# A three-tile ring of PSUM banks in a mixture-of-experts layer, with a LayerNorm moved to ScalarE and the VectorE LayerNorms in another instruction form

**Profile.** The page is one execution under the profiler, slowest core; times in us unless marked ns, Lnnn a source line. Parts: engine busy times, 40 slices in busy tenths (PEclk is TensorE's granted clock), DMA queues, the critical chain, the costliest instruction groups (busy, mean ns, idle before and its releaser), DMA issues.

```text
span 1197.2 us, 18752 instructions
## 1 busy us (share of the span) xinstructions
PE 894.4 (75%) x6874; PEld 538.9 (45%) x6874; DVE 649.3 (54%) x1989; ACT 449.4 (38%) x762; POOL 342.8 (29%) x445
## 2 busy tenths in 40 slices
PE   4788888786772398998887655664268899988984
PEld 2344444475551266777776322221124444444442
DVE  3545564452768465766756455453155666665542
ACT  2555665532241164431111222122114555555552
POOL 2011123324536243444533223223111212112111
PEclk8888998898885598988977667667659999999987
DMA  9100000123210000000000000000122221212200
GB/s 354 41 1 1 1 11 14 41 78 89 58 40 20 3 1 1 1 1 1 2 1 1 0 0 1 0 1 9 54 90 72 77 66 49 76 62 78 77 11 18
DMA packets 41173, 44.91 MB, mean 38 GB/s; under 512 B 3412, under 2 KB 34260, under 8 KB 40660
## 3 DMA queue, kind: packets, MB, share of 16 engines
q1 hardware_dynamic: 38168, 39.09, 9.9%
q0 software_dynamic: 2048, 4.20, 1.1%
q10 hardware_dynamic: 864, 0.39, 0.1%
HBM read 26.76 MB, written 16.52 MB: 36 GB/s over the span
## 4 chain that ended last, share of the span: by engine, by line
PE 51%; DVE 24%; POOL 8%; issue 6%; ACT 4%; DMA 3%; SPq 2%; POOLq 0%; DVEq 0%; ACTq 0%
PE BANK L1976 4%; DVE xn L175 4%; PE BANK L1980 3%; PE BANK L195 3%; PE BANK L2317 3%; PE BANK L287 3%; PE BANK L2293 2%; PE BANK L2299 2%; PE BANK L2275 2%; PE BANK L1641 2%; DVE shared L2426 2%; SPq L2221 2%; PE BANK L2281 2%; DVE arena L2008 2%; DVE arena L361 2%
## 5 line engine op out<-in xcount | busy, mean ns | idle before, releaser
L2426 DVE TENSOR_REDUCE shared<-BANK 128x6 f32<-128x768 f32 x128 | 121.9, 954 | 108.4 <-PE BANK L2281 108.3
L339 ACT ACTIVATE shared<-BANK 128x1024 f32<-128x1024 f32 x128 | 125.2, 1025 | 91.2 <-PE BANK L270 90.9
L2545 ACT ACTIVATE z_mem<-BANK 128x768 f32<-128x768 f32 x128 | 103.2, 809 | 98.4 <-PE BANK L2299 97.1
L2008 DVE SCALAR_TENSOR_TENSOR arena<-BANK,arena 128x128 f32<-128x128 f32 x96 | 28.9, 345 | 89.7 <-ACT arena L2045 89.7
L1976 PE MATMUL BANK<-e_M,xT 128*128 128x512 f32 x64 | 55.5, 966 | 28.9 <-DVE tmp L2008 21.7
L2275 PE MATMUL BANK<-W 128*128 128x256 bf16 x256 | 55.1, 301 | 29.1 <-issue 22.7
L287 PE MATMUL BANK<-shared,arena 128*32 128x256 f32 x1024 | 76.0, 419 | 0.2 <-ACT shared L339 0.2
L2045 ACT ACTIVATE arena<-BANK,arena 128x128 f32<-128x128 f32 x128 | 36.5, 377 | 83.2 <-PE BANK L1980 83.2
L175 DVE TENSOR_SCALAR xn<-X,mv,rstd 128x128 f32<-128x128 f32 x96 | 60.7, 695 | 2.8 <-POOL rstd L168 2.8
L2293 PE MATMUL BANK<-W 128*128 128x256 bf16 x256 | 51.7, 285 | 8.6 <-DVE tmp L2416 6.8
L270 PE MATMUL BANK<-arena 32*128 32x256 bf16 x512 | 49.6, 288 | 10.1 <-ACT shared L339 7.2
(11 more groups left out here) (314 smaller groups left out, 1963.3 us busy)
## 6 DMA issues: line engine op xcount, KB each, us to landing
z_dramq<-arena SPq DMA_DIRECT2D x16, 192.0 KB, 2.4
z_dramk<-arena SPq DMA_DIRECT2D x16, 192.0 KB, 2.6
arena<-z_dramq SPq DMA_DIRECT2D x32, 96.0 KB
arena<-z_dramk SPq DMA_DIRECT2D x32, 96.0 KB
f_in<-f_none SPq DMA_DIRECT2D x2, 1472.0 KB, 23.4
arena<-f_in SPq DMA_DIRECT2D x10, 256.0 KB, 3.0
f_out<-arena SPq DMA_DIRECT2D x10, 256.0 KB, 2.4
W<-w_dram SPq DMA_DIRECT2D x1, 2291.5 KB, 11.5
```

The costliest lines, as they stand in the source:

```text
L339: act.activation(a_w[n % RING_W].rearrange("p r k s -> p (r k s)"), BANK[:, 2 * (n % 2):2 * (n % 2) + 2, :].rearrange("p b s -> p (b s)"), ...
L2426: dve.tensor_reduce(z_mx[S % 2][:, d, :, :], BANK[:, k:k + 2, 0:P + SEQ].rearrange("p r (m c) -> p r m c", m=3), AX.X, ALU.max).then_inc(z ...
L2545: act.activation(z_e[:, n % RING_E, :, :], BANK[:, k:k + 2, 0:P + SEQ], ACT.Exp).then_inc(z_exp, 1)
```

**Starting point.**

| what | value |
|---|---|
| median of 3 runs | 1208.09 us (1205.91 to 1208.35) |
| the profiled execution's own time, and its span | 1199.2 us, 1197.2 us |
| busy: PE, DVE, ACT, POOL | 894.4 (75%), 649.3 (54%), 449.4 (38%), 342.8 (29%) |
| L2_ffn, 659 to 829 us: busy PE, DVE, ACT, POOL | 104.7, 79.9, 41.0, 44.7 us |
| granted PE clock in 680 to 760 us (inside L2_ffn) | 0.67, PE busy 49.1 of 80 us |
| granted PE clock in 420 to 600 us | 0.90, PE busy 159.8 of 180 us |
| granted PE clock in 830 to 1197 us (L3_both) | 0.87, PE busy 285.2 of 367 us |

**Reference program.**

```python
probs = jax.nn.softmax(xf @ Wr, axis=-1)
topk_p, topk_i = jax.lax.top_k(probs, 2)
mask = topk_i[:, :, None] == jnp.arange(e_cnt)[None, None, :]
for e in range(8):
    hmix = hmix + jnp.where(mask[:, :, e][:, :, None], (xf @ Wi[e])[:, None, :], 0.0)
for e in range(8):
    o = o + jnp.where(mask[:, :, e][:, :, None], einsum('tkh,hd->tkd', hmix, Wo[e]), 0.0)
out = jnp.sum(o * topk_p[:, :, None], axis=1)
```

**Patch.** In L2_ffn: transposes always use bank 0 and logits bank 1, and the expert products go round three pairs of banks (2/3, 4/5, 6/7), tile by tile, so that tile n waits for tile n - 3. The sums are taken per tile, four chained instructions in a row, where before the chains of two tiles alternated. The normalization of units 2 to 7 is an ACTIVATE on ScalarE (`x * rstd + shift`, with shift = -mean * rstd made by two more small GpSimd operations). The small router operations are grouped otherwise. Everywhere else, the LayerNorms that stay on VectorE change from `tensor_scalar` to `scalar_tensor_tensor`, whose second operand is rstd broadcast along the tile, so that two operands are tensors in SBUF. A zero column of L1_ffn is written by ScalarE in place of VectorE.

```diff
+        def n_root(pool, n):
+            p = n % 2
+            pool.wait_ge(ln_mom, n + 1)
+            pool.tensor_tensor(shift[p][:, :], mv[p][:, :, 0], minus[:, :], ALU.mult)
+            pool.tensor_tensor(rstd[p][:, :], mv[p][:, :, 1], eps[:, :], ALU.add).then_inc(ln_eps, 1)
+            pool.wait_ge(ln_eps, n + 1)
+            pool.tensor_tensor(rstd[p][:, :], rstd[p][:, :], half[:, :], ALU.pow).then_inc(ln_pow, 1)
...
+            pool.tensor_tensor(shift[p][:, :], shift[p][:, :], rstd[p][:, :], ALU.mult).then_inc(ln_rstd, 1)
+        def n_normal_act(act, n):
...
+                last = act.activation(xn[p][:, t, :], X[:, u * TU + t, :], ACT.Identity, bias=shift[p][:, t:t + 1],
+                                      scale=rstd[p][:, t:t + 1])
...
         def n_normal(dve, n):
-                last = dve.tensor_scalar(xn[p][:, t, :], X[:, u * TU + t, :], mv[p][:, t, 0:1], rstd[p][:, t:t + 1],
-                                         ALU.subtract, ALU.mult)
+                last = dve.scalar_tensor_tensor(xn[p][:, t, :], X[:, u * TU + t, :], mv[p][:, t, 0:1],
+                                        rstd[p][:, t:t + 1].broadcast_to([P, C]), ALU.subtract, ALU.mult)
...
             def e_turn_pe(pe, u):
-                if u >= 2:
-                    pe.wait_ge(e_part, 16 * (u - 1))
+                n = UNITS * e_l + u
+                pe.wait_ge(ln_norm, n + 1)
+                if u:
+                    pe.wait_ge(ln_T, n)
                 else:
-                    pe.wait_ge(h_tmp, UNITS - 1 + u)
-                n_turn(pe, UNITS * e_l + u)
+                    pe.wait_ge(h_tmp, UNITS - 1)
+                for t in range(TU):
+                    last = pe.transpose(BANK[:, 0, t * P:(t + 1) * P], xn[u % 2][:, t, :], w("ident"))
...
                 def experts(u, t):
-                    if t == 0:
-                        pe.wait_ge(e_wtd, u + 1)
-                    if j or u >= 2:
-                        before = 16 * u if j else 16 * (u - 2) + 8
-                        pe.wait_ge(e_part, before + 6 + i + 1)
-                    pe.matmul(PS[p][a][:, :], xT[p][:, t * P:(t + 1) * P], e_M[:, 0:4, :],
+                    p, n = u % 2, TU * u + t
+                    k = 2 + 2 * (n % 3)
+                    if n >= 3:
+                        pe.wait_ge(e_part, 4 * (n - 2))
+                    pe.matmul(BANK[:, k, :], xT[p][:, t * P:(t + 1) * P], e_M[:, 0:4, :],
                               start=True, stop=True).then_inc(e_up, 1)
...
                 for u in range(UNITS):
+                    experts(u, 0)
                     if u + 1 < UNITS:
                         e_turn_pe(pe, u + 1)
-                    experts(u, 0)
                     experts(u, 1)
...
-                def combine(u, j, first, count):
-                    for e in range(first, first + count):
-                        for i in range(2):
-                            t, a = 2 * j + i, 2 if i == 0 else 0
+                def combine(u, t):
+                    p, n = u % 2, TU * u + t
+                    for e in range(4):
...
+                            dve.wait_ge(e_part, 4 * n + e)
...
                 for u in range(UNITS):
-                    combine(u, 0, 0, 2)
+                    combine(u, 0)
                     if u + 2 < UNITS:
                         n_stats(dve, UNITS * l + u + 2)
                     if u + 1 < UNITS:
                         e_logits_dve(dve, u + 1)
-                    combine(u, 0, 2, 1)
+                    combine(u, 1)
                     if u + 1 < UNITS:
                         e_top_dve(dve, u + 1)
-                    combine(u, 0, 3, 1)
-                    if u + 1 < UNITS:
                         e_index_dve(dve, u + 1)
-                    combine(u, 1, 0, 2)
+                    combine(u, 2)
                     if u + 1 < UNITS:
                         e_hot_dve(dve, u + 1)
-                    if u + 2 < UNITS:
-                        n_normal(dve, UNITS * l + u + 2)
-                    combine(u, 1, 2, 2)
-                    if u + 1 < UNITS:
                         e_weight_dve(dve, u + 1)
+                    combine(u, 3)
...
                 for u in range(UNITS):
+                    parts(u, 0)
                     if u + 1 < UNITS:
                         e_columns_act(act, u + 1)
-                    parts(u, 0)
+                    parts(u, 1)
+                    parts(u, 2)
                     if u + 1 < UNITS:
                         e_exp_act(act, u + 1)
-                    parts(u, 1)
+                    if u + 2 < UNITS:
+                        n_normal_act(act, UNITS * l + u + 2)
+                    parts(u, 3)
```

More of the change, by code:

```diff
@@ L139, in build @@
         eps = sb("eps", [P, TU])
+        minus, shift = sb("minus", [P, TU]), two("shift", [P, TU])
         x_loaded, w_loaded = [sem("x_first"), sem("x_rest")], [sem(f"w_loaded{k}") for k in range(len(packs))]
@@ L143, in build @@
         ln_stats, ln_mom, ln_eps, ln_rstd = sem("ln_stats"), sem("ln_mom"), sem("ln_eps"), sem("ln_rstd")
+        ln_pow = sem("ln_pow")
         ln_norm, ln_tp, ln_T = sem("ln_norm"), sem("ln_tp"), sem("ln_T")
@@ L168, in n_rsqrt @@
             pool.tensor_tensor(rstd[p][:, :], rstd[p][:, :], half[:, :], ALU.pow).then_inc(ln_rstd, 1)
+        def n_root(pool, n):
[5 more added lines that the diff above has]
+            pool.tensor_tensor(rstd[p][:, :], rstd[p][:, :], half[:, :], ALU.pow).then_inc(ln_pow, 1)
+            pool.wait_ge(ln_pow, n - (UNITS * LAYERS.index("L2_ffn") + 2) + 1)
+            pool.tensor_tensor(shift[p][:, :], shift[p][:, :], rstd[p][:, :], ALU.mult).then_inc(ln_rstd, 1)
+        def n_normal_act(act, n):
+            u, p = n % UNITS, n % 2
+            act.wait_ge(ln_rstd, n + 1)
+            act.wait_ge(ln_tp, n - 1)
+            for t in range(TU):
+                last = act.activation(xn[p][:, t, :], X[:, u * TU + t, :], ACT.Identity, bias=shift[p][:, t:t + 1],
+                                      scale=rstd[p][:, t:t + 1])
+            last.then_inc(ln_norm, 1)
         def n_normal(dve, n):
@@ L224, in a_normal @@
                 for t in range(TU):
-                    last = dve.tensor_scalar(xn[u % 2][:, t, :], X[:, u * TU + t, :], mv[u % 2][:, t, 0:1],
-                                             rstd[u % 2][:, t:t + 1], ALU.subtract, ALU.mult)
+                    last = dve.scalar_tensor_tensor(xn[u % 2][:, t, :], X[:, u * TU + t, :], mv[u % 2][:, t, 0:1],
+                                        rstd[u % 2][:, t:t + 1].broadcast_to([P, C]), ALU.subtract, ALU.mult)
                 last.then_inc(ln_norm, 1)
@@ L587, in f_normal_dve @@
                 for t in range(TU):
-                    last = dve.tensor_scalar(f_xn[:, TU * u + t, :], X[:, u * TU + t, :], f_mv[:, t, 0:1],
-                                             f_rstd[:, t:t + 1], ALU.subtract, ALU.mult)
+                    last = dve.scalar_tensor_tensor(f_xn[:, TU * u + t, :], X[:, u * TU + t, :], f_mv[:, t, 0:1],
+                                        f_rstd[:, t:t + 1].broadcast_to([P, C]), ALU.subtract, ALU.mult)
                 last.then_inc(ln_norm, 1)
@@ L697, in s_normal @@
                 for t in range(TU):
-                    last = dve.tensor_scalar(xn[u % 2][:, t, :], X[:, u * TU + t, :], f_mv[:, t, 0:1],
-                                             f_rstd[:, t:t + 1], ALU.subtract, ALU.mult)
+                    last = dve.scalar_tensor_tensor(xn[u % 2][:, t, :], X[:, u * TU + t, :], f_mv[:, t, 0:1],
+                                        f_rstd[:, t:t + 1].broadcast_to([P, C]), ALU.subtract, ALU.mult)
                 last.then_inc(ln_norm, 1)
@@ L814, in back @@
                     for t in range(TU):
-                        last = dve.tensor_scalar(y[:, t, :], y[:, t, :], mv[u % 2][:, t, 0:1],
-                                                 rstd[u % 2][:, t:t + 1], ALU.subtract, ALU.mult)
+                        last = dve.scalar_tensor_tensor(y[:, t, :], y[:, t, :], mv[u % 2][:, t, 0:1],
+                                        rstd[u % 2][:, t:t + 1].broadcast_to([P, C]), ALU.subtract, ALU.mult)
                     last.then_inc(f_n, 1)
@@ L1452, in build @@
                                                        sem("m_sq"), sem("m_vps"))
-            m_out, m_pad = sem("m_out"), sem("m_pad")
+            m_out = sem("m_out")
             m_l = LAYERS.index("L1_ffn")
@@ L1485, in m_dve @@
             def m_dve(dve, l):
-                for p in range(2):
-                    last = dve.memset(m_x[p][:, :, 0:1], 0.0)
-                last.then_inc(m_pad, 1)
                 for u in range(UNITS):
@@ L1502, in m_pe @@
                     pe.wait_ge(ln_T, UNITS * l + u + 1)
-                    if u == 0:
-                        pe.wait_ge(m_pad, 1)
                     pe.matmul(PS[p][2][:, :], w("m_wkT"), m_x[p][:, :, 1:SEQ + 1], start=True, stop=False)
@@ L1519, in m_act @@
                     act.wait_ge(ln_tp, UNITS * l + u + 1)
```

(108 more changed lines are left out.)

**Estimate beforehand.** The prediction took the serial L2_ffn stage as the bound: units falling from 23.84 to 12.5 us save 8 x 11.3 = 90 us, less a third leaves 58 us, other LayerNorms 0. It forecast 1150 us, between 1126 and 1172.

**Outcome.** Change in run time: -8.1%.

| | before | after |
|---|---|---|
| median of 4 runs | 1207.0 us | 1108.67 us |
| ratio, 95% interval | | 0.9189 (0.9131 to 0.9246) |
| the profiled execution's own time, and its span | 1199.2, 1197.2 us | 1109.61, 1107.8 us |
| up to ScalarE's first weighted part of L2_ffn | 663.7 us | 660.7 us |
| from there to its last | 166.2 us | 76.4 us |

The kernel is 98 us faster, where 58 us were forecast. The three stretches of the profiled executions show where: the stage of L2_ffn lost 89.8 us, the layers ahead of it 3.0 us, and L3_both behind it took 3.4 us more. Together that is 89.4 us. So what the profiles have to explain lies in one stage.

The account below looks back on a forecast made before the run.

Parts of the forecast that it names:

- nothing overlapped in L2_ffn: In L2_ffn TensorE stops while ScalarE and VectorE read a pair of tiles' banks; one unit takes 23.84 us.
- a unit would come to cost about what its busiest engine needs: L2_ffn after the change: TensorE needs some 8 us at high clock or 17 us at low, VectorE about 11 us.
- TensorE running three tiles ahead: In L2_ffn the change lets TensorE run three tiles ahead, so a unit should cost its busiest engine's time: 12.5 us.
- the lost pairing of VectorE's links: VectorE's sums in L2_ffn: 16 links at 0.345 us plus some 0.09 us of hand-over are 7 us a unit.
- A unit of 12.5 us: One unit of L2_ffn falls from 23.84 us to 12.5 us, saving 11.3 us in each of eight units.
- VectorE's term of 11 us: VectorE per unit of L2_ffn: 7 us of links plus 3 to 4 us of statistics and router work, about 11 us.
- mostly high with dips: TensorE's clock in L2_ffn, granted 0.67 before, would be mostly high with short gaps, as in stages at 0.87 and 0.90.
- start, end and clock dips take a third of the 90 us: L2_ffn's eight units save 90 us at best; start, end and clock dips take a third, leaving 58 us.
- the other LayerNorms gain 0 us, give or take 8: LayerNorms outside L2_ffn, as four in L2_attn at 3.02 us, stay blocked beside GpSimd in the new form: 0 us, ±8.
- a two-tensor product that was stretched beside GpSimd: The weight product of L1944, two tensors in SBUF, takes 1.22 us while GpSimd works; the new form should be blocked too.
- The way to a slower kernel: Low clock, L2_ffn saves only 35 us; waits of 1.26 us in 40 other units cost 50 us: 1223 us; slower 0.03.

**Why the gain was larger than forecast: where the prediction held and where it failed.**

**The main cause.** Most of the 98 us come from one thing: ScalarE's weighted parts and VectorE's sums of a tile are taken together, tile by tile. With the same two bank pairs the kernel took 1108.82 us with tile by tile sums, and 1188.92 us with the sums of two tiles alternating, which is 79 us by the ratios to the kernel before (0.9218 and 0.9872). When the chains of two tiles alternate, the banks of both come free at the end, and TensorE has nowhere to write while VectorE and ScalarE read: in this stage it stood for 57.9 us with alternating sums, and for 6.9 us tile by tile. When a tile's sums stand together, one pair of banks is free for TensorE after them, and all engines work at once. Three bank pairs in place of two added nothing that could be measured (1108.67 and 1108.82 us). The separate banks for transposes and logits and TensorE's new order gained nothing on their own: with them, and alternating sums, the kernel took 1188.92 us, and with the normalization moved and the old banks and order 1179.11 us. The stages of these two are 10 us apart, so the tile by tile order is worth 69 to 79 us, by which of them it is compared with.

**The second cause.** Moving the normalization of L2_ffn to ScalarE is worth 24 us by itself (1179.11 us with this part alone, ratio 0.9804), and 28 us (by the length of the stage) to 31 us (by ratios, 0.9444 against 0.9189) on top of the tile by tile order, where the kernel with the normalization back on VectorE took 1132.54 us. On VectorE it meets GpSimd's additions and takes about 3.2 us, and the next unit's transposes wait for it. The shares depend on the order in which the parts are added: with the normalization left on VectorE, all the rest of the change is worth 67 us.

**That nothing overlapped in L2_ffn, and that a unit would come to cost about what its busiest engine needs: right in the main.** A unit took 23.84 us in the middle of the stage and takes 9.76 us now, of which TensorE is busy for 8.7 us and VectorE for 8.5 us; over the stage they went from 61% and 47% busy to 87% and 85%.

**That the overlap comes from TensorE running three tiles ahead: not so.** With two bank pairs instead of three the kernel took 1108.82 us, against 1108.67 us. What made the engines overlap is the order of the sums, which the forecast counted only as a cost, for the lost pairing of VectorE's links. That the overlap came as forecast was in this respect luck: both parts were in the same change.

**A unit of 12.5 us: too long by 2.7 us, or 22 us over eight units.** This is the first term of the sum that failed. VectorE's term of 11 us was too large: it is busy for 8.71 us in 10 us, so some 8.5 us a unit. A link of the dependent chain came to 1.11 us for three and 0.37 us for one, not 0.43 us, and the router's weight product is no longer stretched, since GpSimd now does not work beside it: its median is 192 ns, where it was 1207 ns. The clock was expected to be mostly high with dips: it was 1.00 in every window of 10 us between 670 and 730 us, and TensorE was busy for some 8.9 us in 10 of most of them. And what sets the time was misnamed: by the chain of waits it is the loop of GpSimd and ScalarE, of 6.65 us of GpSimd work, 2.4 us of ScalarE work and 0.7 us of hand-overs, to which the change itself added two small GpSimd operations and the normalization. The forecast had no term for it.

**That start, end and clock dips take a third of the 90 us: wrong, and the step that put the forecast out.** It took 32 us off, without a row that showed such a loss, and no such loss came. The stage went from 166.2 to 76.4 us, which is 89.8 us. That the 90 us fit is luck: the 23.84 us were a unit in the middle, and the mean of the stage was 166.2 / 8 = 20.8 us, so the unit before was too long by 24 us over eight units, and the unit after by 22 us, and the two cancel. The medians are 98 us apart and the two profiled executions 89.6 us; the kernel before ran from 1196.52 to 1208.35 us, and no profile places the rest in a stage.

**That the other LayerNorms gain 0 us, give or take 8: right.** With the old form everywhere the kernel took 1106.27 us (ratio 0.9199, against 0.9189). Four normalizations in L2_attn beside GpSimd's work take 3.15 us in the new form and took 3.02 us in the old one. The argument, from a two-tensor product that was stretched beside GpSimd, was the right row to look at. The Trainium skill says the same in "SBUF — State Buffer", section "Who interferes with whom": a VectorE instruction with two SBUF inputs contends with a GpSimd instruction that reads SBUF, and tensor_scalar can contend where its operands let it enter a two-port mode. The traces agree with the contention: four normalizations beside GpSimd take 3.15 us and 3.02 us, where one away from it takes 0.34 us. Which port it is they do not show.

**The range.** The way to a slower kernel that was named, TensorE at the low clock and the new form waiting for one more GpSimd operation, did not come: the clock was 0.97 over the stage, and four normalizations took 3.15 us instead of 3.02 us. The range ended at 1126 us, 17 us above what was measured; without the loss of a third the same sum gives 1118 us.

**What stays open.** What the clock would be worth apart from the waits. The expert matmul instruction takes 0.43 us or 0.86 us by the clock. Between alternating and tile by tile sums, TensorE's busy time fell by 27.8 us and its standing time by 51.1 us with the same 208 instructions; so some 28 of the 79 us are clock, but the clock rose together with the end of the waits. Two extra matmuls in each gap, with alternating sums, did not hold the clock at 1 in the profiled execution (0.83 in most windows), and the runs scattered from 1159 to 1193 us. Tile by tile sums in the old layout of banks, without banks of their own for transposes, were not tried, so it is not shown that the separate banks are dispensable. Nor was a ring of one pair.

**What to carry to other kernels.**

When a consumer works through two buffers in turns to hide its own latency, both buffers come free together and the producer stands still; finishing one buffer before the next costs the consumer a little (here 0.37 us a link instead of 0.26 us) and lets the producer run. Look at when buffers come free before adding more of them: here the third pair of banks was worth nothing that could be measured. And when a stage stops being serial, add up the loop of each engine with its partners, GpSimd and ScalarE too, as the next limit can be an engine that was busy for a quarter of the stage before.

**What the runs showed of the hardware.**

- Dependent links on VectorE cost about 0.1 us more than alternating ones: three dependent sums took 1.11 us, three of two alternating chains 0.87 us, for an instruction of 348 ns and 345 ns.
- ScalarE's normalization of a 128x128 tile takes 477 to 505 ns as an instruction and 1.65 us for four. On VectorE four of them take 3.02 to 3.22 us beside GpSimd's work, though an undisturbed one has 0.34 us. In the kernel after none of the ScalarE ones was longer than 505 ns. But their GpSimd neighbours had mostly ended when they ran, so this does not show that ScalarE could not be disturbed.
- In the kernel before, TensorE worked in bursts in this stage, busy for 105.1 of 172 us, and the granted clock was 0.70. In the kernel after it worked with only short gaps, busy for 69.6 of 80 us, and the granted clock was 0.97. With alternating sums and extra matmuls in the gaps it was busy for some 15 of 20 us, and the clock was 0.83.
